# First batch norm applied in place, with six graphs of the second product in split precision

**Trace summary.** The page is one execution under the profiler, slowest core; times in us unless marked ns, Lnnn a source line. Parts: engine busy times, 40 slices in busy tenths (PEclk is TensorE's granted clock), DMA queues, the critical chain, the costliest instruction groups (busy, mean ns, idle before and its releaser), DMA issues.

```text
span 289.0 us, 3963 instructions; the slowest of 8 cores (285.8 to 289.0 us)
## 1 busy us (share of the span) xinstructions
PE 277.1 (96%) x1362; PEld 224.7 (78%) x1362; DVE 199.0 (69%) x529; ACT 169.1 (58%) x335; POOL 126.6 (44%) x154
## 2 busy tenths in 40 slices
PE   7599999999999999999999999989999999999996
PEld 6588888888875446788878677778889898888896
DVE  1588898999588998684657566676799766523412
ACT  2476887799847999167248565756844125423330
POOL 1438799889741878717989100050008201000000
PEclk9999999999999999999999999999999999999999
DMA  6999000000150000000040000004000000000002
GB/s 102 316 335 329 24 0 3 0 1 0 41 215 1 0 0 0 3 0 2 0 145 0 0 2 0 0 3 128 0 2 0 0 2 0 0 2 0 0 0 75
DMA packets 4195, 12.53 MB, mean 43 GB/s; under 512 B 592, under 2 KB 2000, under 8 KB 3280
## 3 DMA queue, kind: packets, MB, share of 16 engines
q1 hardware_dynamic: 4032, 12.26, 13.3%
q10 hardware_dynamic: 144, 0.02, 0.1%
HBM read 11.76 MB, written 0.52 MB: 42 GB/s over the span
## 4 chain that ended last, share of the span: by engine, by line
PE 80%; DVE 9%; ACT 6%; issue 3%; DMA 1%; POOL 0%; DVEq 0%; ACTq 0%; POOLq 0%
PE bank L56 19%; PE bank L58 19%; PE bank L57 19%; PE bank L965 7%; PE bank L1370 3%; PE bank L1972 2%; PE bank L497 2%; DMA H<-adj_dram 1%; ACT bank L1413 1%; ACT lstm_gate_g L1413 1%; ACT lstm_tanh L1423 1%; DVE WqT_lo L1801 1%; PE bank L1328 1%; DVE bank L1473 1%; DVE lstm_h L1483 1%
## 5 line engine op out<-in xcount | busy, mean ns | idle before, releaser
L595 ACT ACTIVATE XN<-x_rest,shift,rstd 128x128 f32<-128x128 f32 x56 | 23.1, 487 | 4.4 <-DVE shift L680 4.4
L56 PE MATMUL bank<-AhT_hi,HN_hi 128*128 128x512 f32 x64 | 25.2, 394 | 0.3 <-DVE AhT_lo L714 0.3
L58 PE MATMUL bank<-AhT_hi,HN_lo 128*128 128x512 f32 x64 | 24.9, 390 | 0.0
L57 PE MATMUL bank<-AhT_lo,HN_hi 128*128 128x512 f32 x64 | 24.9, 389 | 0.0
L1029 ACT ACTIVATE Y<-H,bn_shift,bn_scale 128x512 f32<-128x512 f32 x32 | 23.1, 801 | 1.3 <-DVE bn_shift L1086 0.9
L965 PE MATMUL bank<-Y,W2T 128*128 128x512 f32 x48 | 21.5, 594 | 0.1
L626 ACT ACTIVATE H<-bank,vec 128x512 f32<-128x512 f32 x32 | 20.9, 682 | 0.8 <-PE bank L58 0.3
L400 POOL TENSOR_TENSOR HN_lo<-XN,HN_hi 128x512 fp32r<-128x512 f32 (+1 forms) x14 | 17.8, 1270 | 7.1 <-DVE HN_hi L734 7.1
L1413 ACT ACTIVATE bank<-bank,lstm_bias 128x256 f32<-128x256 f32 (+2 forms) x28 | 15.0, 537 | 9.1 <-PE bank L1370 7.7
L727 DVE BATCH_NORM_STATS2 st<-H 128x6 f32<-128x512 f32 x30 | 18.8, 678 | 0.2
L965 PEld LDWEIGHTS bank<-Y,W2T 128*128 128x128 f32 x48 | 9.0, 190 | 10.8 <-issue 7.4
(11 more groups left out here) (351 smaller groups left out, 854.2 us busy)
## 6 DMA issues: line engine op xcount, KB each, us to landing
x_rest<-x_dram SPq DMA_DIRECT2D x3, 1024.0 KB, 12.9
H<-adj_dram SPq DMA_DIRECT2D x4, 256.0 KB, 8.5
AT_raw<-adjT_dram SPq DMA_DIRECT2D x1, 1024.0 KB, 17.4
P_raw<-adj_dram SPq DMA_DIRECT2D x1, 1024.0 KB, 20.0
WihT<-L_WihT_dram SPq DMA_DIRECT2D x1, 1024.0 KB, 5.4
WqT_raw<-adjT_dram SPq DMA_DIRECT2D x1, 1024.0 KB, 4.8
WhhT<-L_WhhT_dram SPq DMA_DIRECT2D x1, 768.0 KB, 6.8
X<-x_dram SPq DMA_DIRECT2D x2, 256.0 KB, 7.3
```

Source lines behind the costliest of these rows:

```text
L56: nc.tensor.matmul(out, w[0], m[0], start=first, stop=False)
L57: nc.tensor.matmul(out, w[0], m[1], start=False, stop=False)
L58: return nc.tensor.matmul(out, w[1], m[0], start=False, stop=last)
L595: last = nc.scalar.activation(XN[s][:, t], xin(2 * q + s)[:, t], ACT.Relu, bias=shift[:, s, t:t + 1], scale=rstd[:, s, t:t + 1])
```

**Timings so far.**

| what | value |
| --- | --- |
| time before, median of 3 | 290.33 us (290.26 to 291.28) |
| the profiled execution | 291.35 us |
| its span on the slowest core | 289.0 us |
| spans of the 8 cores | 285.8 to 289.0 us |
| granted TensorE clock by core | 0.988 to 1.0 |
| TensorE matmul busy | 277.1 us (96%) |
| VectorE busy | 199.0 us (69%) |
| ScalarE busy | 169.1 us (58%) |
| GpSimd busy | 126.6 us (44%) |

**Computes.**

```python
def _L0_gnn_ref(features, A, W1, b1, g1, be1, W2, b2, g2, be2):
    ...
    A_hat = A_norm * dinv[:, None] * dinv[None, :]
    agg = jnp.einsum('nm,bmd->bnd', A_hat, features)
    x = agg.reshape(-1, d)
    h = jax.nn.relu(_batchnorm(x @ W1.T + b1, g1, be1))
    out = h @ W2.T + b2
    out = _batchnorm(out, g2, be2)
    return out.reshape(b, n, -1)
...
h = jnp.maximum(_layernorm(x, axis=-1), 0.0)
x = x + _L0_gnn_ref(h, adj, ...)
```

**Patch.**

`Y1` and its ring go: ScalarE writes the normed half back into `H1`, and from the third graph on one instruction covers two graphs (1024 columns). It no longer waits for a place in the ring. Six graphs (8, 9, 12, 13, 14, 15) instead of four are multiplied in parts. The higher part of a graph, both halves in one instruction, is made by ScalarE (8, 12, 14, 15) or VectorE (9, 13); the lower part, in place in `H1`, by VectorE (8, 9, 13, 14) or GpSimd (12, 15). The tables `HI_BESIDE` and `LO_BESIDE` tell ahead of the statistics of which graph VectorE does this. ScalarE's first rounding of the square of `P`, which is written over `H1`, now waits for the first eight graphs' products. Two semaphores are used a second time for the new parts.

```diff
--- before.py
+++ after.py
@@ -163,19 +163,18 @@
 
 
         L0 = Region(WTS.end)
+        H1_at = L0.at
         H1 = L0.take("H1", [P, C1, B, N])
         As = H1[:, 0, 0:NT]
         Y1_at = L0.at
         AhT = L0.take2("AhT", [P, NT, N])
-        Y1_RING = Region(Y1_at, MATRIX)
-        Y1, Y1_LO = [], []
-        for k in range(4):
-            Y1.append(Y1_RING.take(f"Y1_{k}", [P, C1, N]))
-            Y1_LO.append(nc.alloc_sbuf_tensor_at(f"Y1_lo_{k}", [P, C1, N], f32r, offset=Y1_RING.last))
+        Y1_HI_PLACE = Region(Y1_at, MATRIX + 4 * 4 * N)
+        Y1_HI = [Y1_HI_PLACE.take(f"Y1_hi_{k}", [P, C1, N], f32r) for k in range(6)]
+        Y1_LO = nc.alloc_sbuf_tensor_at("Y1_lo", [P, C1, B, N], f32r, offset=H1_at)
         AG_at = L0.at
         AG = [L0.take2(f"AG{s}", [P, N]) for s in range(2)]
 
-        Y1_HI = [nc.alloc_sbuf_tensor_at(f"Y1_hi_{k}", [P, C1, N], f32r, offset=AG_at + 4 * C1 * N * k) for k in range(2)]
+        assert AG_at + 4 * 4 * N == Y1_HI_PLACE.end
         w1n, W1T = L0.take_raw2("W1T", [P, C1 * P])
         W2T = L0.take("W2T", [P, C1, D])
         W2_parts = L0.take2("W2_parts", [P, C1, D])
...
@@ -819,7 +818,7 @@
             return bank[4 + b] if b < OWN else bank[(b - OWN) % 4]
 
         def y_count(b, h):
-            return b + C1 * h + 1 if b < 2 else C1 * b + h + 1
+            return b + C1 * h + 1 if b < 2 else 4 + C1 * (b // 2 - 1) + h + 1
 
         POW_BANK = (FIRST_POWER_BANK, 6, 7, 6)
 
@@ -944,9 +943,11 @@
 
 
         Y_PART, P_PART = "y", "p"
-        SPLIT_BESIDE = {0: ((P_PART, 0),), 1: ((P_PART, 1),), 2: ((P_PART, 2),), 3: ((P_PART, 3),),
-                        6: ((Y_PART, 9),), 8: ((Y_PART, 11),), 10: ((Y_PART, 13),), 12: ((Y_PART, 15),)}
-        SPLIT_Y = [which for b in sorted(SPLIT_BESIDE) for what, which in SPLIT_BESIDE[b] if what == Y_PART]
+        SPLIT_Y = (8, 9, 12, 13, 14, 15)
+        HI_ON_ACT = (8, 12, 14, 15)
+        LO_ON_DVE = (8, 9, 13, 14)
+        HI_BESIDE = {6: (9,), 9: (13,)}
+        LO_BESIDE = {7: (8, 9), 9: (13,), 12: (14,)}
 
         @block.tensor
         def _(pe):
@@ -957,12 +958,15 @@
                     if b in SPLIT_Y:
                         k = SPLIT_Y.index(b)
                         pe.wait_ge(s_wlo, 3)
-                        pe.wait_ge(s_y1lo, C1 * k + h + 1)
-                        last = products(w2_bank(b)[:], tuple(part[:, h] for part in W2_parts), (Y1_HI[k % 2][:, h], Y1_LO[b % 4][:, h]),
+                        if b in LO_ON_DVE:
+                            pe.wait_ge(s_Phi, NT + C1 * LO_ON_DVE.index(b) + h + 1)
+                        else:
+                            pe.wait_ge(s_y1lo, C1 * (k - sum(c in LO_ON_DVE for c in SPLIT_Y[:k])) + h + 1)
+                        last = products(w2_bank(b)[:], tuple(part[:, h] for part in W2_parts), (Y1_HI[k][:, h], Y1_LO[:, h, b]),
                                         h == 0, h == C1 - 1)
                     else:
                         pe.wait_ge(s_y, y_count(b, h))
-                        last = nc.tensor.matmul(w2_bank(b)[:], W2T[:, h], Y1[b % 4][:, h], start=(h == 0), stop=(h == C1 - 1))
+                        last = nc.tensor.matmul(w2_bank(b)[:], W2T[:, h], H1[:, h, b], start=(h == 0), stop=(h == C1 - 1))
                 last.then_inc(s_w2, 1)
 
             def chain(i):
@@ -1026,7 +1030,7 @@
             def bn1_applied(b, h):
                 if b < 2:
                     act.wait_ge(s_sc, 4 * h + 4)
-                nc.scalar.activation(Y1[b % 4][:, h], H1[:, h, b], ACT.Relu,
+                nc.scalar.activation(H1[:, h, b], H1[:, h, b], ACT.Relu,
                                      bias=bn_shift[:, h:h + 1], scale=bn_scale[:, h:h + 1]).then_inc(s_y, 1)
 
             bn1_std(0, 2)
@@ -1035,11 +1039,16 @@
             bn1_applied(1, 0)
             bn1_applied(0, 1)
             bn1_applied(1, 1)
-            for b in range(2, B):
-                if b >= 4:
-                    act.wait_ge(s_w2, b - 3)
+            for q in range(1, PAIRS):
                 for h in range(C1):
-                    bn1_applied(b, h)
+                    nc.scalar.activation(H1[:, h, 2 * q:2 * q + 2], H1[:, h, 2 * q:2 * q + 2], ACT.Relu,
+                                         bias=bn_shift[:, h:h + 1], scale=bn_scale[:, h:h + 1]).then_inc(s_y, 1)
+                for b in HI_ON_ACT:
+                    if b // 2 == q:
+                        k = SPLIT_Y.index(b)
+                        act.wait_ge(s_y, y_count(b, C1 - 1))
+                        nc.scalar.activation(Y1_HI[k][:], H1[:, :, b], ACT.Copy).then_inc(s_whi, 1)
+            act.wait_ge(s_w2, 2 * NT)
             power_hi(act, 2, 0, bank[POW_BANK[0]][:])
             act.wait_ge(s_bnmv, 2 * C1 + 1)
             nc.scalar.activation(bn_std[:, C1:C1 + 1], bn[:, C1, 1:2], ACT.Sqrt, bias=eps_col[:]).then_inc(s_bnstd, 1)
@@ -1112,9 +1121,18 @@
                 nc.vector.tensor_copy(Pn[0][:, t], Pn_raw[:, t]).then_inc(s_Pnhi, 1)
 
             def y_hi(b):
+                k = SPLIT_Y.index(b)
+                dve.wait_ge(s_y, y_count(b, C1 - 1))
+                nc.vector.tensor_copy(Y1_HI[k][:], H1[:, :, b]).then_inc(s_y1hi, 1)
+
+            def y_lo(b):
+                if b in HI_ON_ACT:
+                    dve.wait_ge(s_whi, 3 + HI_ON_ACT.index(b) + 1)
+                else:
+                    dve.wait_ge(s_y1hi, SPLIT_Y.index(b) - sum(c in HI_ON_ACT for c in SPLIT_Y[:SPLIT_Y.index(b)]) + 1)
                 for h in range(C1):
-                    dve.wait_ge(s_y, y_count(b, h))
-                    nc.vector.tensor_copy(Y1_HI[SPLIT_Y.index(b) % 2][:, h], Y1[b % 4][:, h]).then_inc(s_y1hi, 1)
+                    nc.vector.tensor_tensor(Y1_LO[:, h, b], H1[:, h, b], as_f32(Y1_HI[SPLIT_Y.index(b)][:, h]),
+                                            ALU.subtract).then_inc(s_Phi, 1)
 
             def p2_sum(t):
 
@@ -1129,8 +1147,12 @@
 
 
             for b in range(B):
-                for what, which in SPLIT_BESIDE.get(b, ()):
-                    (P_hi if what == P_PART else y_hi)(which)
+                if b < NT:
+                    P_hi(b)
+                for which in HI_BESIDE.get(b, ()):
+                    y_hi(which)
+                for which in LO_BESIDE.get(b, ()):
+                    y_lo(which)
                 if 1 <= b < 1 + NT:
                     p2_sum(b - 1)
                 if b == B - 1:
@@ -1214,9 +1236,14 @@
             for t in range(NT):
                 P_lo(t)
             for k, b in enumerate(SPLIT_Y):
+                if b in LO_ON_DVE:
+                    continue
+                if b in HI_ON_ACT:
+                    pool.wait_ge(s_whi, 3 + HI_ON_ACT.index(b) + 1)
+                else:
+                    pool.wait_ge(s_y1hi, k - sum(c in HI_ON_ACT for c in SPLIT_Y[:k]) + 1)
                 for h in range(C1):
-                    pool.wait_ge(s_y1hi, C1 * k + h + 1)
-                    nc.gpsimd.tensor_tensor(Y1_LO[b % 4][:, h], Y1[b % 4][:, h], as_f32(Y1_HI[k % 2][:, h]), ALU.subtract).then_inc(s_y1lo, 1)
+                    nc.gpsimd.tensor_tensor(Y1_LO[:, h, b], H1[:, h, b], as_f32(Y1_HI[k][:, h]), ALU.subtract).then_inc(s_y1lo, 1)
 
             pool.wait_ge(s_lw, 32)
             for p in range(2):
```

More of the change, by code:

```diff
@@ L283, in graph_stack_kernel @@
         s_Ahlo = sem("AhT_lo_ready")
-        s_whi = sem("weights_hi_ready")
+        s_whi = sem("weights_hi_then_later_bn1_hi_ready")
         s_wlo = sem("weights_lo_ready")
@@ L303, in graph_stack_kernel @@
         s_ATlo = sem("layer1_matrix_lo_ready")
-        s_Phi = sem("diffusion_matrix_transposed_hi_ready")
+        s_Phi = sem("P_transposed_hi_then_later_bn1_lo_ready")
         s_Pnhi = sem("diffusion_matrix_hi_ready")
```

**After the run.** The edit cost 0.67% of the run time.

The changed kernel takes 292.43 us against 290.30 us before, in the median of six runs each. One of the six runs of the changed kernel, of 322.3 us, was in a slow state, with the cores of one die at a lower granted clock (0.83 to 0.86), and the ratio leaves such runs out. It is 1.0067 with a 95% interval of 1.0045 to 1.0088. That is 1.3 to 2.6 us more, above the range that was given.

The account below looks back on a forecast made before the run. TensorE's back-to-back matmuls were taken to bound the stretch from 93.8 to 119.4 us. Saving 0.68 us and giving back 0.3 to 0.5 gains some 0.3 us: 290.0 us, range 289.2 to 291.1.

Parts of the forecast that it names:

- No stall expected: End of the stretch: ScalarE's parts end at 114.9 us, GpSimd's for graph 15 at 117.5, about when TensorE gets there.
- Its price for a subtraction: VectorE subtracting the first half of graph 8: about 0.64 us, estimated from statistics over the same 512 columns.
- the 0.84: VectorE's rounding of graph 9, after it is free at 105.08 us, was taken to last 0.84 us.
- the copy for graph 9: VectorE's rounding of graph 9; if GpSimd holds it up, graph 8's first half comes a little later than 107.2 us.
- The saving: TensorE's stretch: 1.38 us per graph in parts against 1.72 in fp32, so two more save 0.68 us.
- The wait at graph 8: TensorE could start graph 8 at 106.92 us, VectorE's first half comes at 107.2 or later: 0.3 to 0.5 us stall.
- ScalarE was right: Fourteen instructions of 1024 columns at about 1.15 us and four roundings of about 1.1, from 94.4 to 114.9 us.
- the waits for the ring: ScalarE's waits for a place in the ring cost ScalarE, not TensorE; dropping them saves nothing by itself.
- The prediction's rival: Wide ScalarE instructions save nothing (1.46 us each, roundings 1.2): stage ends over 3 us later, 294 us; slower overall 0.12.

**Why the prediction was wrong.**

The forecast was 290.0 us in a range of 289.2 to 291.1, a tenth of a per cent faster; the kernel takes 292.43 us against 290.30, a ratio of 1.0067 (1.0045 to 1.0088).

**The main cause: VectorE's subtractions with both operands in SBUF met GpSimd's.** The lower part of a graph is its normed values less their rounded higher part, one subtraction of 128 x 512 for each half. VectorE takes 0.62 us for one alone. In the changed kernel its pair for graph 13 ran beside GpSimd's pair for graph 12 and took 3.33 us, that for graph 14 beside GpSimd's for 15 and took 2.36. Alone, VectorE's pair takes 1.24 us and GpSimd's 2.54; at graphs 12 and 13 they ran from 109.70 to 113.50 together, 3.80 us, and at graphs 14 and 15 from 114.01 to 117.58, 3.57 us: the times add up, nearly nothing overlaps. TensorE waited 1.44 us for graph 14's lower part.

Three measurements show it. With VectorE copying from PSUM in place of these four subtractions, everything else the same, a pair took 1.3 us, the stretch from the first product of `W2` to the last statistics fell from 28.0 to 26.5 us, and the kernel to the time of before (ratio 0.9989, 0.9966 to 1.0012). With all twelve subtractions on VectorE, 2.4 us more work for it than in the change, and GpSimd's work held out of the stretch, the stretch was still 1.0 us shorter than in the change. So the load of VectorE was not the cause. And where GpSimd's subtractions were taken out but its next work, the split of the LSTM weights, moved up beside VectorE's, the four for graphs 8 and 9 took 5.08 us instead of 2.47.

The Trainium skill, page "SBUF — State Buffer", section "Who interferes with whom", says that a VectorE instruction with two SBUF inputs contends with a GpSimd instruction that reads SBUF, over a pair of ports that works as an exclusive lock. The trace agrees: 3.80 us for two pairs whose times alone sum to 3.78, and no delay for the instructions that read PSUM.

Not all reading of SBUF is held. In the trace before, a subtraction by VectorE with one operand in PSUM took 0.68 us within one of GpSimd's. The statistics of `H`, with one operand in SBUF, took 0.67 to 0.69 us in the 18 places where a two-operand instruction of GpSimd ran beside them, and no more than 0.70 in all 30:

```profile
L727 DVE BATCH_NORM_STATS2 st<-H 128x6 f32<-128x512 f32 x30 | 18.8, 678 | 0.2
```

**The step that failed: "No stall expected" for graphs 12 to 15.** The prediction let ScalarE and GpSimd deliver the parts of the last graphs in time and priced VectorE only up to graph 9. Its price for a subtraction, 0.64 us, was right for an instruction alone, and the wait of TensorE for graph 14, at nothing, measured 1.44. A sign was in the trace before, where copies from SBUF to SBUF are held too: two of the same shape on VectorE took 0.84 us in one place and 2.20 in another, where GpSimd was subtracting:

```profile
105.04 2.20 DVE L1117 CAST Y_hi<-Y 128x512 fp32r<-128x512 f32 x2
...
105.69 1.28 POOL L1219 TENSOR_TENSOR Y_lo<-Y,Y_hi 128x512 fp32r<-128x512 f32 x1 [0.37 <-DVE Y_hi L1117]
```

The prediction used the 0.84 and named GpSimd as a hindrance to VectorE only at the copy for graph 9.

**The saving fits.** Two more graphs in parts were to save 0.68 us of TensorE's time, less a wait of 0.3 to 0.5: some 0.3 us in all. With the collision taken out by the copies from PSUM the stretch was 26.5 us instead of 26.7, that is 0.2 us gained.

**The wait at graph 8 was right.** The prediction counted 0.3 to 0.5 us in which TensorE waits for the lower part of graph 8, the first in parts. It was 0.41, with VectorE's subtractions there running while GpSimd idled.

**ScalarE was right.** Estimated were 1.15 us for 1024 columns and about 1.1 for a rounding, measured 1.15 and 1.0 to 1.06. Its last higher part was done at 114.5 on the clock of the trace before, where 114.9 was estimated. The batch norm in place and in pairs alone, with the parts as before, made no difference: ratio 1.0007 (0.9988 to 1.0026). That also bears out that the waits for the ring cost TensorE nothing.

**The way in which it might end slower was another one.** The prediction's rival was that wide instructions on ScalarE save nothing, 1.46 us each. They took 1.15, and the loss came by an engine that it had not followed.

**A second cause was not foreseen: 0.35 us of pause.** From the start of the last statistics to that of their aggregation it takes 0.80 us before and 1.15 after, on all eight cores, with the same code there. The pause is long in the three kernels with 531 instructions on VectorE (529 before): the change, the change without GpSimd's subtractions, and the change with copies from PSUM. It is 0.78 to 0.80 in those with 525, 529, 532 and 535. The 532 are those of the change without GpSimd's subtractions, with GpSimd kept quiet and one tiny copy more on VectorE, well ahead of the pause. GpSimd's work is not behind it: without its subtractions it did nothing during the pause of 1.15 us, and before the change it was rounding weights during that of 0.80. So the pause goes with the number of VectorE's instructions, and perhaps with where this one stands in its program; by what mechanism is open.

Together: 1.3 us in the stretch and 0.35 us of pause make 1.65 of the 1.95 us measured, within its interval of 1.3 to 2.6. The last 0.3 us are not assigned.

**What to carry to other kernels.**

When work is shared between VectorE and GpSimd, draw both engines' instructions on one time line. Where a VectorE instruction with two operands in SBUF, or a copy from SBUF to SBUF, overlaps with a GpSimd instruction that reads SBUF, add the times: here they added, so that sharing the subtractions made the stretch 1.0 us longer than leaving all of them to VectorE with GpSimd quiet. A duration taken from a trace holds for its neighbourhood only; look for the same instruction at its slowest, and at what ran beside it. Moving GpSimd's work out of one stretch puts it beside something else: twice it met VectorE's next subtractions, and twice the short chain of scale and shift, where one blocked 128 x 1 instruction cost about 1 us. In one of these runs four of the five cores whose TensorE waited 1.9 us for that chain then ran at the lower clock for some 3 us, which cost another 1.6; so look at the granted clock behind a wait that has grown.

**What had not been expected of the hardware.**

An instruction of 128 x 1 with two operands in SBUF, 0.17 us by itself, took 0.58 us beside a GpSimd rounding of 0.61 and 1.13 beside a GpSimd subtraction of 1.27: how long it is held goes by the neighbour's length, not by its own. And the kernels with two instructions more on VectorE than before showed 0.35 us more in one place on every core, where those with three or six more did not.
